# Self-attention head outputs packed into two full tiles by DMA, and the first stage reordered

## The chip, the cores and the metric

The kernel runs on one core of one Trainium2 chip. The metric is the device time of one execution in microseconds (us). The kernel before takes 1626.82 us, the median of three runs (1626.52 to 1626.93). The profiler recorded one further execution.

## What is computed

A pre-norm decoder layer over 8 sequences of 256 rows and width 256, all in float32 at the interface:

```python
x = x + attn(layernorm(x))        # causal self-attention: 16 heads of 16; q, k, v, then out @ wo.T
x = x + xattn(layernorm(x), ctx)  # 16 heads over 1601 context rows of 64, low-rank key and value weights
x = x + ffn(layernorm(x))         # bitlinear: gate (sigmoid) * up, then down; activations quantised per row
```

The change touches the last step of self-attention:

```python
out = jnp.einsum('bhqk,bkhd->bqhd', att, v).reshape(B, S, HIDDEN)   # 16 heads x 16 = 256 columns
return out @ wo.T
```

## The kernel before

The core's five instruction streams (TensorE "PE", VectorE "DVE", ScalarE "ACT", GpSimd "POOL", and SyncE "SP", which issues every DMA) are written out by hand and synchronised by semaphores. Each stream runs in program order.

**The main loop.** Cross-attention is the bulk of the work. Batch b is cut into four quarters q of four heads, and each quarter into 13 steps t, one for each tile of 128 context rows. So a batch has 52 steps, numbered n = 13q + t. In each step PE makes two score halves (lines 1603 and 1604), some of 32 chunks for the next quarter's row maxima (line 1586), and at four of the 13 steps three or four context products at once (line 1613). ACT exponentiates the scores (line 939), POOL and DVE add up the probabilities, and DVE reduces the chunks (line 1208). A quarter's first scores need its row of maxima: PE transposes it at t = 11 (`max_rows`, line 1593), ACT copies it out, and SP moves it by one 4 KB DMA (`shift_row`, line 477).

**Side work.** While batch b's cross-attention runs, self-attention of batch b + 1 (`a_side`) and the rest of batch b - 1 (`d_side`: out projection, feed-forward) are threaded into the steps. The plans of lines 131 to 141 say at which step n a piece is done on each engine. Within a step the `d_side` pieces come ahead of the `a_side` pieces. The pieces use two PSUM banks, `p_side` 0 and 1, in a fixed order, so each piece waits until the piece before it in its bank has been read.

**Self-attention's output.** The 16 heads go in four groups g of four. `att_v` (lines 1446, 1447) writes head 4g + hl to partitions 32 hl to 32 hl + 31 of a bank: 16 rows of a head, then 16 rows of zeros, since `vs` has its values padded to 32 columns. ACT copies the bank to `attT[:, g, :]` (pieces `pv0` to `pv3`, at steps 18, 23, 28 and 33). The piece `op` (step 34, line 1495) multiplies by `woP`, `wo` transposed and padded with zero rows in the same way: for each of two row tiles it accumulates over the four groups, eight matmuls. Then DVE adds the residual and takes statistics (`op`, line 1122), POOL makes the scales (`lnb`, step 35, lines 604 to 610), ACT normalises (`x2`, step 36, line 793) and PE transposes (`x2T`, step 37, line 1504). The context keys of the next batch are transposed by the pieces `k0`, `k1` (step 33) and `k2`, `k3` (step 35; line 1513); the quantised input of the feed-forward is rounded by ACT (`xq`, step 35) and transposed by PE (`x3T`, step 38, line 1537).

**SP's stream** in a batch: in each quarter `inverses` (the sums of the quarter before, lines 484 to 490), in quarter 0 `spread` (16 DMAs of 128 KB for the next batch's keys and queries, line 471), in quarter 2 `load_x` and `load_kv`, and at the end of each quarter `shift_row`.

**The first stage** has no cross-attention to hide in. It loads and transposes weights, runs self-attention of batch 0 in slots 0 to 26 (`FIRST_PE`, `FIRST_ACT`, `FIRST_DVE`), folds the cross-attention weights of eight head pairs (`fold(hp, stage)`: stage 1 of pair hp in slot 3hp + 1, stages 0 and 2 in slot 3hp + 3, stage 3 in slot 3hp + 5), and quantises and transposes three feed-forward matrices (`ff_quantise` on POOL, lines 736 to 740; `ff_transposes` on PE, line 1701, at slots 8, 13 and 18). Within a slot the self-attention pieces come first, then the folds, then the feed-forward transposes. `wo` is loaded by two DMAs whose runs are 64 bytes long (line 532), into a tile that POOL has set to zero. From slot 21 on, the queries and the 32 chunks of the first quarter are made.

## Time and profile before

| | |
|---|---|
| median of three runs | 1626.82 us |
| the profiled execution | 1625.73 us, its span 1623.9 us |
| PE | 1518.0 us busy, 93% |
| POOL | 1090.0 us, 67% |
| DVE | 961.4 us, 59% |
| ACT | 873.4 us, 54% |
| mean granted TensorE clock | 0.975 of full |
| DMA queue q1 | 45.14 MB, 15.6% of the 16 engines' span |

The span is the time from the first to the last instruction of the profiled execution. "Busy" counts an engine's own instructions; a matmul's row shows its modelled length, and matmuls overlap, so the distance between the starts of two groups says what the first one cost. A float32 matmul shows as two rows. "Idle before" is the time in which the engine waited, with what ended the wait. "SPq" rows are the issue of a DMA by SP, not its transfer.

### The profile page before, as it was taken

The numbers are of one execution on the slowest core, as the hardware profiler recorded it, in microseconds if no ns is written. First come the engines' busy times: TensorE is split into PE (matmuls) and PEld (weight loads), VectorE is DVE, ScalarE is ACT, GpSimd is POOL, SyncE is SP. The second block draws the span as 40 slices with busy tenths as digits, with TensorE's granted clock in tenths as the row PEclk, the third lists the DMA queues.
The fourth block names the chain that finished last, engine by engine and source line by source line (L and its number), as shares of the span: only waits on it lengthen the run. The fifth ranks groups of instructions, "written<-read, shape, count | busy, mean of one in ns | idle before, by whom it ended". The sixth has DMA issues, their size and how long they took to land.

```text
span 1623.9 us, 23484 instructions
## 1 busy us (share of the span) xinstructions
PE 1518.0 (93%) x7664; PEld 929.1 (57%) x7678; DVE 961.4 (59%) x1883; ACT 873.4 (54%) x1932; POOL 1090.0 (67%) x1023
## 2 busy tenths in 40 slices
PE   4788999999999999999999999999999999999996
PEld 3454556566665655556665655556665656556543
DVE  2233466565766566666666576656667576666635
ACT  2452357554765466554755466555665466554453
POOL 1450387678867787567867788568867787666771
PEclk9797799999999999999999999999999999999998
DMA  7630220004000310004000410004000400000000
GB/s 143 137 89 6 38 32 8 24 7 60 8 24 8 49 25 8 17 14 59 8 25 8 58 15 22 4 14 59 8 24 14 57 10 8 4 18 3 13 7 14
DMA packets 77460, 46.64 MB, mean 29 GB/s; under 512 B 41372, under 2 KB 73116, under 8 KB 77340
## 3 DMA queue, kind: packets, MB, share of 16 engines
q1 hardware_dynamic: 77340, 45.14, 15.6%
q8 instruction: 63, 1.03, 0.3%
q14 instruction: 57, 0.47, 0.1%
HBM read 25.86 MB, written 2.22 MB: 17 GB/s over the span
## 4 chain that ended last, share of the span: by engine, by line
PE 76%; issue 8%; DVE 7%; ACT 3%; POOL 2%; DMA 2%; SPq 1%; DVEq 0%; ACTq 0%; POOLq 0%
PE p_pv L1613 22%; PE p_mx L1586 11%; PE p_sc L1603 10%; PE p_sc L1604 9%; DVE pmax L1208 3%; PE p_mx L1575 3%; PE p_side L1527 3%; PE p_side L1437 2%; PE p_side L1466 2%; PE p_mx L1622 1%; PE p_side L1495 1%; PE p_side L1428 1%; DMA lent<-attT 1%; ACT probs L939 1%; ACT ps L807 1%
## 5 line engine op out<-in xcount | busy, mean ns | idle before, releaser
L1208 DVE TENSOR_REDUCE pmax<-p_mx 128x1 f32<-128x402 f32 x1024 | 544.2, 569 | 386.9 <-PE p_mx L1586 375.1
L679 POOL TENSOR_TENSOR acc<-acc,probs 128x512 f32<-128x512 f32 x512 | 639.3, 1279 | 73.8 <-ACT probs L939 72.3
L939 ACT ACTIVATE probs<-p_sc 128x512 f32<-128x512 f32 (+1 forms) x832 | 471.8, 596 | 355.5 <-PE p_sc L1604 347.1
L1613 PE MATMUL p_pv<-probs,kv 128*64 128x512 f32 (+1 forms) x1664 | 386.7, 601 | 0.0
L1603 PE MATMUL p_sc<-Q,K 128*128 128x512 f32 (+1 forms) x832 | 365.9, 440 | 7.9 <-ACT probs L939 6.3
L1586 PE MATMUL p_mx<-K,Q 128*128 128x402 f32 x1024 | 330.6, 371 | 15.3 <-DVE pmax L1208 11.4
L1604 PE MATMUL p_sc<-Q,K 128*128 128x512 f32 (+1 forms) x832 | 328.7, 395 | 0.0
L1586 PEld LDWEIGHTS p_mx<-K,Q 128*128 128x128 f32 x1024 | 184.6, 190 | 188.4 <-issue 111.8
L1613 PEld LDWEIGHTS p_pv<-probs,kv 128*64 128x64 f32 (+1 forms) x1664 | 108.3, 137 | 207.7 <-issue 181.9
L648 POOL TENSOR_TENSOR ps<-ps,s_inv 128x512 f32<-128x512 f32 x96 | 119.3, 1243 | 132.4 <-DVE s_inv L1117 131.8
L1603 PEld LDWEIGHTS p_sc<-Q,K 128*128 128x128 f32 (+1 forms) x832 | 153.6, 185 | 58.5 <-ACT probs L939 23.4
L1604 PEld LDWEIGHTS p_sc<-Q,K 128*128 128x128 f32 (+1 forms) x832 | 154.4, 186 | 8.5
L1228 DVE TENSOR_TENSOR acc<-acc,probs 128x1024 f32<-128x1024 f32 (+1 forms) x95 | 136.4, 1435 | 12.0 <-POOL acc L679 7.0
L807 ACT ACTIVATE ps<-p_side,s_nm 128x128 f32<-128x128 f32 (+1 forms) x256 | 104.3, 420 | 34.4 <-DVE s_nm L1108 34.4
L788 ACT ACTIVATE pT<-p_side 128x512 f32<-128x512 f32 (+2 forms) x105 | 62.3, 593 | 83.1 <-PE p_side L1437 81.2
L1108 DVE TENSOR_REDUCE s_nm<-p_side 128x2 f32<-128x512 f32 (+1 forms) x96 | 65.9, 686 | 52.2 <-PE p_side L1429 51.4
L654 POOL CAST Q<-Q 64x1024 fp32r<-64x1024 f32 x32 | 33.0, 1030 | 94.7 <-ACT Q L788 94.7
L676 POOL TENSOR_TENSOR acc<-probs 128x512 f32<-128x512 f32 x64 | 79.9, 1266 | 7.5 <-ACT probs L939 7.5
L1200 DVE TENSOR_TENSOR Q<-p_mx,Q 64x512 fp32r<-64x512 f32 x64 | 44.1, 690 | 58.9 <-ACT Q L788 57.7
L604 POOL TENSOR_SCALAR ln_vea<-ln_mva 128x2 f32<-128x2 f32 x8 | 1.9, 232 | 109.1 <-DVE ln_mva L1084 105.4
L1428 PE MATMUL p_side<-lent 128*128 128x128 bf16 (+1 forms) x256 | 46.8, 250 | 24.8 <-ACT ps L807 13.1
L1575 PE MATMUL p_mx<-x2T,M 128*128 128x256 f32 x256 | 63.7, 393 | 0.4 <-ACT N L788 0.4
(288 smaller groups left out, 1636.2 us busy)
## 6 DMA issues: line engine op xcount, KB each, us to landing
lent<-attT SPq DMA_DIRECT2D x88, 128.0 KB, 5.3
sums<-r_dram SPq DMA_DIRECT2D x62, 128.0 KB, 2.9
lent<-k_rest SPq DMA_DIRECT2D x40, 128.0 KB, 6.6
kv_in<-in_ctx_dram SPq DMA_DIRECT2D x8, 384.0 KB
x_in<-in_x_dram SPq DMA_DIRECT2D x8, 256.0 KB, 3.5
out_dram<-xn SPq DMA_DIRECT2D x7, 256.0 KB, 2.2
probs<-in_L_xattn_Wq_dram SPq DMA_DIRECT2D x12, 128.0 KB, 2.3
probs<-in_L_xattn_Wo_dram SPq DMA_DIRECT2D x12, 128.0 KB, 2.4
```

Of the source, the lines that this page charges most:

```text
L648: pool.tensor_tensor(v, v, s_inv[:, n, 0:nh].unsqueeze(2).to_broadcast([P, nh, w]), ALU.mult).then_inc(s_norm, 1)
L676: pool.tensor_tensor(a[:, cs], probs[:, slot(b, q, 0), cs], probs[:, slot(b, q, 1), cs], ALU.add).then_inc(add_pool[s], 1)
L679: pool.tensor_tensor(a[:, cs], a[:, cs], probs[:, slot(b, q, t), cs], ALU.add).then_inc(add_pool[s], 1)
L807: ins = act.activation(ps[n % 2][:, j * w:(j + 1) * w], a_bank(f"s{n}")[:, j * w:(j + 1) * w], ACT.Exp, bias=s_nm[:, n, j:j + 1], accum_ou ...
L939: act.activation(probs[0:m, slot(b, q, t), s * QC:(s + 1) * QC], p_sc[0:m, s, :], ACT.Exp).then_inc(p_ready[s], 1)
L1208: dve.tensor_reduce(pmax[q % 2][:, c // 4, c % 4:c % 4 + 1], m_bank("mx", b, q, c)[:, 0:CH], AX.X, ALU.max).then_inc(m_out[M_BANK["mx", b, ...
L1228: dve.tensor_tensor(a[0:m, :], a[0:m, :], probs[0:m, slot(b, q, t), :], ALU.add).then_inc(add_dve, 1)
L1575: ins = pe.matmul(m_bank("qp", b, q)[:, c * S:(c + 1) * S], M[:, kt, hp * P:(hp + 1) * P], x2T[bp][:, kt, :], start=kt == 0, stop=kt == KT ...
L1586: pe.matmul(m_bank("mx", b, q, c)[:, 0:CH], Q1[q % 2][:, r * P:(r + 1) * P], K1[bp][:, CH_AT[k]:CH_AT[k] + CH], start=True, stop=True).the ...
L1603: pe.matmul(p_sc[0:m, s, :], K1[bp][:, ks], Q1[q % 2][:, cs], start=True, stop=False)
L1604: pe.matmul(p_sc[0:m, s, :], K2[bp][:, ks], Q2[q % 2][:, cs], start=False, stop=True).then_inc(sc_full[s], 1)
L1613: ins = pe.matmul(p_pv[s * DC:(s + 1) * DC, :], kv[bp][0:m, t, 0:DC], probs[0:m, slot(b, q, t), s * QC:(s + 1) * QC], start=t == 0, stop=t ...
```

## The change

- **Packing.** A new tile `attP` holds the 256 head columns without padding: `[128, 2, 256]`. A new step `pack(b, g)` on SP waits for ACT's copy of group g and issues four DMAs, one for each head, each of 16 partitions with 1 KB. In the main loop groups 0 and 1 are packed in quarter 1 and groups 2 and 3 in quarter 2, in each case behind `inverses` and ahead of `load_x`, `load_kv` and `shift_row`.
- **`op`** multiplies `attP` by `woT`, an unpadded transpose of `wo`: four matmuls instead of eight. It waits for all 16 DMAs.
- **Plans.** `op` goes from step 34 to 35 on PE and DVE, `k2` and `k3` from 35 to 34, `x3T` from 38 to 36, and ACT's `xq` from 35 to 34.
- **Opening.** `wo` is loaded by one DMA of whole rows and transposed by four instructions instead of eight; the zeroing of its tile and SP's wait for it are gone.
- **First stage.** In slots 4, 19 and 20 the folds come ahead of the self-attention pieces. The feed-forward transposes move from slots 8, 13, 18 to 10, 15, 20. In slot 21 the first queries are read out ahead of the fold.

```diff
-D_PE = plan(out0=8, out1=9, x3T=38, gu0=40, ...
+D_PE = plan(out0=8, out1=9, x3T=36, gu0=40, ...
...
-D_ACT = plan(x3=13, xq=35, x3T=38, g0=40, ...
+D_ACT = plan(x3=13, xq=34, x3T=36, g0=40, ...
...
-A_DVE = plan(..., k0=33, k1=33, op=34, k2=35, k3=35)
+A_DVE = plan(..., k0=33, k1=33, k2=34, k3=34, op=35)
...
-FF_T_AT = {8: 0, 13: 1, 18: 2}
+FF_T_AT = {10: 0, 15: 1, 20: 2}
+FOLDS_FIRST = (4, 19, 20)
...
+            def pack(b, g):
+
+                if g == 0:
+                    sp.wait_ge(side_full[A_BANK["op"]], a_at(b - 1, "op"))
+                sp.wait_ge(side_out[A_BANK[f"pv{g}"]], a_at(b, f"pv{g}"))
+                for hl in range(4):
+                    row = 64 * (g % 2) + HD * hl
+                    sp.dma_start(attP[row:row + HD, g // 2, :], attT[HP * hl:HP * hl + HD, g, :]).then_inc(att_packed, 16)
...
-            for name, w in (("wq", wq), ("wk", wk), ("wv", wv)):
+            for name, w in (("wq", wq), ("wk", wk), ("wv", wv), ("wo", wo)):
                 sp.dma_start(small_w[name], w.rearrange("(t p) n -> p t n", p=P)).then_inc(w_loaded, 16)
-            sp.wait_ge(cst, 9)
-            for t in range(2):
-                sp.dma_start(small_wo[:, t, :, 0:HD],
-                             wo[t * P:(t + 1) * P, :].rearrange("p (h d) -> p h d", h=NH)).then_inc(w_loaded, 16)
...
             for m in range(1, 3):
                 fold_loads(m + 2)
+                if m == 2:
+                    pack(0, 0)
                 ff_loads(m)
             for hp in range(5, NH // 2):
                 fold_loads(hp)
+                pack(0, hp - 4)
...
+                    if q == 1 and not last(b):
+                        pack(b + 1, 0)
+                        pack(b + 1, 1)
+                    if q == 2 and not last(b):
+                        pack(b + 1, 2)
+                        pack(b + 1, 3)
                     if q == 2 and b + 2 < NB:
                         load_x(b + 2, bp)
                         load_kv(b + 2)
...
             for s in range(SLOTS):
+                if s in FOLDS_FIRST:
+                    for hp, stage in FOLD_AT.get(s, ()):
+                        fold(hp, stage)
                 for name in FIRST_ACT.get(s, ()):
                     a_side(0, 0, name)
-                for hp, stage in FOLD_AT.get(s, ()):
-                    fold(hp, stage)
+                if s == FIRST_QUERIES:
+                    q_highs(0, 0)
+                if s not in FOLDS_FIRST:
+                    for hp, stage in FOLD_AT.get(s, ()):
+                        fold(hp, stage)
...
                 if name == "op":
                     pe.wait_ge(side_out[A_BANK["op"]], a_at(b, "op") - 1)
                     o = a_bank("op")
-                    pe.wait_ge(side_out[A_BANK["pv3"]], a_at(b, "pv3"))
+                    pe.wait_ge(att_packed, at(att_packed, b, 256))
                     for tt in range(TT):
-                        for g in range(4):
-                            ins = pe.matmul(o[:, tt * DM:(tt + 1) * DM], attT[:, g, tt * P:(tt + 1) * P], woP[:, g, :],
-                                            start=g == 0, stop=g == 3)
+                        for kt in range(KT):
+                            ins = pe.matmul(o[:, tt * DM:(tt + 1) * DM], attP[:, kt, tt * P:(tt + 1) * P], woT[:, kt, :],
+                                            start=kt == 0, stop=kt == KT - 1)
```

The PE and DVE loops of the first stage are reordered like ACT's.

## Rows read from the trace of the kernel before

**Rows 1.** Windows: busy us of each engine, granted clock, DMA share, GB/s.

```profile
164.00:168.00 4.00, 4.00 (x9) 1.69 (x8) 0.94 (x2) 0.75 (x2) 0.00 (x0) 0.50 0.00 0
...
400.00:600.00 200.00, 194.00 (x1013) 119.82 (x1018) 129.52 (x260) 118.87 (x266) 150.07 (x142) 1.00 0.14 22
```

**Rows 2.** PE's waits from 0 to 200 us: us in total, times, longest.

```profile
PE p_side L1665 <- DMA acc<-in_L_attn_wo_dram: 12.3, 1, 12.3
PE p_side L1428 <- DMA lent<-attT: 11.4, 1, 11.4
PE p_mx L1701 <- POOL ctxT L740: 5.3, 2, 3.0
```

**Rows 3.** Timeline of PE, steps 34 to 39 of one batch: start us, us.

```profile
654.61 3.62 PE L1495 MATMUL p_side<-woP,attT 128*128 128x256 f32 x16
...
659.55 0.66 PE L1513 MATMUL p_side<-ident,kv 128*128 128x128 f32 x5
...
666.37 0.27 PE L1593 MATMUL p_mx<-ident,nmax 128*8 128x128 f32 x1 [0.44 <-DVE nmax L1216]
...
667.87 0.40 PE L1537 MATMUL p_side<-identb,pT 128*128 128x128 bf16 x4
...
669.70 0.59 PE L1603 MATMUL p_sc<-Q,K 128*128 128x512 f32 x1
```

**Rows 4.** Timelines of ACT, DVE and again ACT in the same steps.

```profile
652.13 0.38 ACT L788 ACTIVATE attT<-p_side 128x256 f32<-128x256 f32 x1 [3.73 <-PE p_side L1447]
...
658.33 0.69 DVE L1122 TENSOR_TENSOR x<-p_side,x_in 128x512 f32<-128x512 f32 x1 [2.24 <-PE p_side L1495]
...
662.06 1.08 ACT L793 ACTIVATE xn<-x,ln_nbb,ln_rsb 128x256 f32<-128x256 f32 x2
```

**Rows 5.** DMAs of the page, and line 484: KB, median us to landing; issue ns min/median/max.

```profile
lent<-attT SPq DMA_DIRECT2D x88, 128.0 KB, 5.3
...
s<-sums SPq DMA_DIRECT2D x62, 2.0 KB, 1.8
...
L484 SPq DMA_DIRECT2D s<-sums x62: 500/576/1582, 236.1 to 1561.2; - x62
```

**Rows 6.** The one quarter in the main loop whose first scores waited: SP, then PE.

```profile
1548.81 0.69 SPq L477 DMA_DIRECT2D Q<-nmaxT  x1
...
1550.70 0.48 PE L1603 MATMUL p_sc<-Q,K 128*128 128x512 f32 x1 [1.07 <-DMA Q<-nmaxT]
```

**Rows 7.** The end of quarter 1 in the batch of Rows 3: ACT, SP, PE.

```profile
619.74 0.39 ACT L788 ACTIVATE attT<-p_side 128x256 f32<-128x256 f32 x1 [2.83 <-PE p_side L1447]
...
621.68 0.73 SPq L477 DMA_DIRECT2D Q<-nmaxT  x1
...
624.41 0.58 PE L1603 MATMUL p_sc<-Q,K 128*128 128x512 f32 x1
```

**Rows 8.** First stage: SP's `wo` loads, POOL's fourth quantised half, SP's two next fold loads.

```profile
6.16 3.51 SPq L532 DMA_DIRECT2D acc<-in_L_attn_wo_dram  x2
...
95.29 1.04 POOL L740 TENSOR_SCALAR ctxT<-probs 128x1024 bf16<-128x1024 f32 x1
...
96.74 0.43 SPq L504 DMA_DIRECT2D ctxT<-in_L_xattn_Wq_dram  x1
...
110.53 0.47 SPq L510 DMA_DIRECT2D probs<-in_L_xattn_W_kr_dram  x1
```

**Rows 9.** First stage, from `op` to the chunks: PE (with ACT's query copies between).

```profile
121.25 3.67 PE L1495 MATMUL p_side<-woP,attT 128*128 128x256 f32 x16
...
131.06 1.11 PE L1737 MATMUL p_sc<-x,ctxT 64*128 64x64 f32 x4
...
135.23 2.91 PE L1575 MATMUL p_mx<-x2T,M 128*128 128x256 f32 x8
...
141.30 1.20 ACT L788 ACTIVATE Q<-p_mx 64x512 fp32r<-64x512 f32 x2
...
143.56 3.24 PE L1586 MATMUL p_mx<-K,Q 128*128 128x402 f32 x7 [2.58 <-DVE Q L1200]
```

More of the change, by code:

```diff
@@ L967, in _ @@
                 ins.then_inc(wt_out, 1)
-            act.wait_ge(wt_full, 3)
-            evac(wvT[:, :, :], p_side[:, 0, :]).then_inc(wt_out, 1)
-            for n in range(2):
-                act.wait_ge(wt_full, 4 + n)
-                evac(woP[:, 2 * n:2 * n + 2, :], p_side[:, (3 + n) % 2, :]).then_inc(wt_out, 1)
+            for n, dst in ((2, wvT), (3, woT)):
+                act.wait_ge(wt_full, n + 1)
+                evac(dst[:, :, :], p_side[:, n % 2, :]).then_inc(wt_out, 1)
             def ff_transposed(m):
@@ L1300, in _ @@
             for s in range(SLOTS):
-                for name in FIRST_DVE.get(s, ()):
-                    a_side(0, 0, name)
+                if s not in FOLDS_FIRST:
+                    for name in FIRST_DVE.get(s, ()):
+                        a_side(0, 0, name)
+                if s == FIRST_QUERIES:
+                    q_lows(0, 0)
                 for hp, stage in FOLD_AT.get(s, ()):
@@ L1305, in _ @@
                         fold_first(hp)
-                if s == FIRST_QUERIES:
-                    q_lows(0, 0)
+                if s in FOLDS_FIRST:
+                    for name in FIRST_DVE.get(s, ()):
+                        a_side(0, 0, name)
                 for c in FIRST_CHUNKS.get(s, ()):
@@ L1743, in _ @@
             for s in range(SLOTS):
+                if s in FOLDS_FIRST:
+                    for hp, stage in FOLD_AT.get(s, ()):
+                        fold(hp, stage)
                 for name in FIRST_PE.get(s, ()):
@@ L1754, in _ @@
                         chunk(0, 0, 0, c)
-                for hp, stage in FOLD_AT.get(s, ()):
-                    fold(hp, stage)
+                if s not in FOLDS_FIRST:
+                    for hp, stage in FOLD_AT.get(s, ()):
+                        fold(hp, stage)
                 if s in FF_TOT_AT:
```

41 lines of the change are left out of this document (16 added, 25 removed).

## The prediction

> **What bounds the kernel now.** I read the page's busy shares first, then windows over the span, then PE's waits, and last the timelines of one batch and of the first stage. Two regimes show. In the main loop PE is busy 194 of 200 us at full clock, and no other engine is above 150 [rows 1]: a microsecond of PE work taken out there is worth up to a microsecond, unless a new wait takes its place. The first stage, up to about 181 us, is different. PE waits 12.3 us for the last weight DMA, 11.4 us for the spread of keys and queries and 5.3 us for POOL's quantised weights [rows 2], and late in the stage it works at a granted clock of 0.50, the 1.2 GHz level [rows 1]. What counts there is the chain from engine to engine.
>
> **Part 1, fewer matmuls in `op`.** The sixteen rows of `op` have 3.62 us, or 0.226 us for a row [rows 3]; the last one's end overlaps the next scores, so that these start some 3.3 us after `op`. Eight rows go: 8 x 0.226 = 1.81 us for each batch. Of the eight batches seven have their self-attention in the main loop, so the ceiling there is 7 x 1.81 = 12.7 us.
>
> **Part 2, when the packed data lands.** ACT ends the copy of group 3 at 652.13 + 0.38 = 652.5 [rows 4]. SP is free by then: groups 2 and 3 stand behind `inverses`, and group 2 was copied long before. The trace has no DMA of 16 KB inside SBUF. The nearest rows are the 2 KB copy with 1.8 us to landing and 0.58 us of issue, and the 128 KB spread with 5.3 us [rows 5]; the 4 KB row of maxima is usable 1550.70 - 1548.81 = 1.89 us after its issue starts [rows 6]. I take 1.9 us, because a piece of 16 descriptors is nearest to the small ones, and keep 5.3 us as the other end. So the last of four issues starts at 652.6 + 3 x 0.6 = 654.4 and lands at 656.3. The Trainium skill ("DMA: Bandwidth & Descriptors", Anatomy of one DMA) gives a DMA about 2.0 us of fixed cost, and its rules for kernel authors say to coalesce many small transfers, as under 64 KB one pays mostly overhead; that speaks against sixteen transfers of 16 KB. The 1.8 and 1.9 us of the rows agree with the fixed part. If that overhead were paid in series by the chain, the case would be the slower rival below.
>
> PE gets to the new place of `op` (end of step 35) at 656.7 to 656.9: step 34's scores end at 654.61, `k2` and `k3` take 0.5 to 0.66, and step 35's scores what is left of 659.55 - 654.61 = 4.94 us after the old `op`'s 3.3, that is 1.6 [rows 3]. There is a second condition. `op` uses bank 0 behind `k2`, and DVE reads `k2` only after its three chunk maxima and after ACT's copy, which now stands behind `xq`; I put that at 656.9. So `op` waits about 0.2 us, runs 1.64 us and ends at 658.6.
>
> **Part 3, the pieces that follow.** The chain from DVE's residual add to the end of ACT's normalisation is 658.33 to 663.14, 4.8 us [rows 4]. From 658.7 it would be done by 663.5, early enough for the transpose. But ACT now has `x3T` ahead of `x2` in step 36, and PE makes `x3T` only at the end of step 36, behind three context products: about 663.7 in the new order. So ACT reads `x3T` until 664.4, normalises until 665.5, and then has step 37's exponentials until 666.5. PE's `x2T` waits until 665.5, some 0.4 us, and step 38's second half waits for the exponentials. On the other side `x3T` (0.23 us from start to start) leaves step 38 and fills part of the 0.44 us in which PE waits for the maxima [rows 3]. With all of that the next quarter starts at about 668.75 instead of 669.70: a gain of 0.95 us out of 1.81. The row of maxima is issued at 666.8 and usable at 668.7, just in time.
>
> **Part 4, `shift_row` behind the packing.** In quarter 1 group 1 is copied at 620.13, and the row of maxima was issued at 621.68 with 2.73 us to the scores that need it [rows 7]. Of those 2.73 it needs 1.89 [rows 6], so it has 0.84 us to spare. Four issues of 0.6 hold SP until 622.75 at most: the issue is 1.1 us late and the scores wait about 0.3 us. Behind SP's wait for group 1 stands nothing but this row. In quarter 2 the loads of x and of the context are issued some 7 us later, at about 655. They are used in the next batch, so this costs nothing, unless their transfer is still running when the row of maxima goes out 11 us later.
>
> The net gain in a batch is 0.95 - 0.28 = 0.67 us. Batch 0 of the main loop has no `xq` and `x3T`, so about 1.4 us stays there. Sum: 6 x 0.67 + 1.4 = **5.4 us**. The bounds are 12.7 above (no wait bites) and, with the 1.14 us of new waits at twice that size, 7 x 0.47 = 3 us of loss below.
>
> **Part 5, the opening.** Two `wo` issues took 3.51 us from 6.16 [rows 8] and the last landed at 12.3 [rows 2]. One load of whole rows should land at about 11.1, and four transposes and one copy fewer save another 1.0 us. So keys and queries are spread 2.2 us earlier. The spread itself is bound by the DMA engines and keeps its length.
>
> **Part 6, the attention part of the first stage.** Fold (1, 1), as long at the low clock as fold (5, 3)'s 4.2 us [rows 9], goes into the 11.4 us wait. This gains little at first, since the first scores then wait for their own maximum and exponentials, and the next fold now meets the low clock. The feed-forward transposes two slots later are worth more: PE's 5.3 us of waiting for POOL [rows 2] held back the scores behind them, and these in turn held back POOL's next quantised half. The fourth quantised half was done at 95.29 + 1.04 = 96.3 [rows 8]. I take off 2.2 us for the opening, 3.0 for the longest of those waits, 2.2 for the first set of transposes, which no longer stands before the scores of slots 9 and 10, and 1.4 (an estimate) for the turns of DVE and ACT that waited behind it: 87.5.
>
> **Part 7, the first `op`.** Here the packing costs. SP's stream becomes: two feed-forward loads (the second waits for that quantised half), fold loads 5, pack 1, fold loads 6, pack 2, fold loads 7, pack 3. Fold loads 5 and 6 took 96.74 to 111.0, 14.3 us, and began 0.4 us after that quantised half [rows 8]. With the third set at 7.2 and three packs of 2.4 that is 28.7 us; the last piece lands 1.9 us after its issue starts, 1.3 after SP is done. From 87.9 on this gives 118. PE, 9 us earlier by part 6, would be there by 112 and waits some 6 us, in which its clock falls. So `op` starts at 118 against 121.25 [rows 9]; had part 6 brought nothing it would start at 127.
>
> Behind `op`: before, 22.3 us to the first chunk [rows 9]. That held fold (5, 3) for 4.2 us between the transpose and the queries (131.06 to 135.23) and 3.2 us in which the queries waited behind ACT's fold copies (138.1 to 141.30) [rows 9]. Both come out of the chain. The third set of feed-forward transposes comes in. New chain: `op` 3.6 (half the rows, at half the clock), 0.4 to DVE, 4.8 to the normalised rows, 1.0 transpose, 2.3 feed-forward transposes, 2.9 queries, 2.3 to the first chunk: 17.3 us. So the chunks start at 135.5 instead of 143.56: **8.0 us** of gain, with bounds of 14 (the clock comes back early) and -1 (part 6 brings nothing: 127 + 17.3 = 144.3). The chunks and last folds keep their 37 us.
>
> **The sum.** 5.4 + 8.0 = 13.4 us. The profiled execution took 1625.73 us, its span 1623.9 and 1.8 around it; 1625.73 - 13.4 = 1612.3. It lies 1.1 below the median of the runs shown, so for the median I say 1626.8 - 13.4 = **1613.4 us**. The terms leave 1607 to 1620.
>
> **Rivals.** (a) *The matmul time passes in full*: the waits of parts 2 to 4 are hidden, as PE's 6 idle us in 200 [rows 1] may shift rather than add, and the first stage gives 12: 1626.8 - 12.7 - 12 = 1602. Against it: three margins that I work out at under 1 us. (b) *The first stage gives nothing*, since SP's queue there sets `op` and the walk over the slots was too kind: 1626.8 - 5.4 = 1621.5. (c) *Both are used up*: (b), and 0.7 us more of new waits in each batch: 1626.5. (d) *Slower*: the packed pieces land like the spread, at 5.3 us or, queued behind one another, some more, not like the small copies. `op` then starts at 654.4 + 5.3 = 659.7 or later, and PE, in order, stands before it 2.8 us longer with its scores queued behind: 7 x 2.8 + 3.4 in the first stage = 23, 1636.4. It decides from 13.4 / 8 = 1.7 us of extra wait for each `op` on, that is, from a landing time of 4.2 us. For it speaks only the size of the spread's figure, against it that each piece has a sixteenth of the descriptors. (e) *The clock stays up*: the last folds of the stage, about 17 us at 0.50, run at full clock, since PE has less idle time before them: up to 9 us more, 1604.4. The Trainium skill ("TensorE: Matmul & The Clock Gate", Why this matters for your kernels) says to leave no idle gaps between bursts, as a gap drops the clock and steady work brings it back. The trace bears out the first half; but it also has 0.50 where PE's busy time is 4.00 of 4.00 us [rows 1], in which DVE paces the chunks. That the change doesn't do what it says can be left out: the matmuls are counted by the code.
>
> **Chances.** My forecast 0.42, (a) 0.15, (e) 0.07, (b) 0.14, (c) 0.10, (d) 0.12. A difference of 0.2%, 3.25 us, is about what a measurement of this kernel can tell from no change. Faster by more: 0.42 + 0.15 + 0.07 + most of (b), 0.75. Within: the rest of (b) and nearly all of (c), 0.13. Slower: 0.12. For 8 in 10 the range leaves out the far part of (a) and most of (d): 1600 to 1628.
>
> **What would show each step.** Part 1: eight rows of `op` at about 0.23 us. Part 2: PE's idle time before `op` under 0.5 us, and 1.8 to 2.1 us from issue to landing of the pieces. Part 3: PE waiting for ACT before `x2T`. Part 4: a wait of 0.1 to 0.5 us for the row of maxima at the start of quarter 2. Part 6: the quantised half at about 87.5. Part 7: PE waiting for the packed data before the first `op` for several us, and chunks from about 135.5. The prediction is wrong if a pack lands late, if the walk of part 6 fails, or if a stretch with another clock level is longer or shorter.

## The result, and the profile after

The changed kernel takes **1607.53 us** in the median of 4 runs (1606.41 to 1608.26), the kernel before beside it 1626.67 us: a ratio of 0.9904 with a 95% interval of 0.9879 to 0.9929. That is 19.1 us faster, where 13.4 were forecast; 1613.4 was 5.9 us too high and the range holds the result. In profiled executions 1625.73 became 1606.41 us, and the span 1623.9 became 1604.5. Measured again on another chip, the two kernels' medians are 1605.96 us (e12, four runs) and 1621.42 us (seven runs), 15.5 us apart: the size of the gain depends on which executions of the kernel before it is set against, as e8 shows.

Three marks divide a span: the first chunk of the first stage, the first scores behind it, and the end. Before they lie at 143.56, 180.98 and 1623.9 us, after at 138.20, 168.39 and 1604.5. So of 19.4 us, 5.4 come ahead of the first chunk (forecast 8.0), **7.2 between first chunk and first scores** (37.4 became 30.2; forecast none) and 6.8 in the main loop (1442.9 became 1436.1; forecast 5.4).

The waits of TensorE (PE) from 0 to 200 us, in the kernel after (us in total, times, longest); they answer to [rows 2]:

```profile
PE p_side L1688 <- DMA acc<-in_L_attn_wo_dram: 11.0, 1, 11.0
...
PE p_side L1518 <- DMA attP<-attT: 6.9, 1, 6.9
```

The 5.3 us of waiting for POOL have gone and 6.9 us for the packed data have come. The next view is the timeline of PE in the first stage, which answers to [rows 9], with POOL's quantised half and SP's last packing between (start us, us; [rows 8]):

```profile
88.05 1.05 POOL L756 TENSOR_SCALAR ctxT<-probs 128x1024 bf16<-128x1024 f32 x1
...
115.98 2.44 SPq L483 DMA_DIRECT2D attP<-attT  x4
...
119.79 3.75 PE L1518 MATMUL p_side<-woT,attP 128*128 128x256 f32 x8 [6.93 <-DMA attP<-attT]
...
132.88 1.96 PE L1598 MATMUL p_mx<-x2T,M 128*128 128x256 f32 x8 [0.73 <-issue]
...
138.20 0.79 PE L1609 MATMUL p_mx<-K,Q 128*128 128x402 f32 x3 [0.51 <-issue]
...
168.39 0.77 PE L1626 MATMUL p_sc<-Q,K 128*128 128x512 f32 x1 [0.57 <-issue]
```

Packing 3 ends its issues at 118.42 and `op` starts 1.37 us later, by when PE has stood for 6.93 us. The windows show where the 7.2 us of the second stretch are (busy us of each engine, granted clock, DMA share, GB/s); these lines are from the kernel after:

```profile
140.00:144.00 4.00, 3.94 (x14) 1.83 (x13) 2.32 (x6) 1.20 (x4) 0.00 (x0) 1.00 0.00 0
...
156.00:160.00 4.00, 3.73 (x11) 2.00 (x11) 4.00 (x9) 0.00 (x0) 0.00 (x0) 0.95 0.00 0
160.00:164.00 4.00, 3.60 (x10) 1.58 (x9) 0.49 (x2) 0.67 (x3) 0.00 (x0) 0.50 0.02 4
```

and these from the kernel before:

```profile
144.00:148.00 4.00, 3.93 (x9) 2.01 (x9) 3.48 (x7) 0.00 (x0) 0.00 (x0) 0.50 0.00 0
...
152.00:156.00 4.00, 3.91 (x12) 2.04 (x13) 2.80 (x6) 0.00 (x0) 0.00 (x0) 0.77 0.00 0
156.00:160.00 4.00, 4.00 (x12) 2.19 (x11) 1.64 (x4) 0.66 (x2) 0.00 (x0) 0.50 0.00 0
```

After, the chunks run at a granted clock of 1.00 (2.4 GHz) until nearly 160 us; before, they start at 0.50 (1.2 GHz), come to 0.77 at most up to 156 and are at 0.50 again from there on. In the main loop PE is as full as before, busy 193.28 of the 200 us from 400 on.

Steps 34 to 38 of one batch, timeline of all engines after, which answers to [rows 3] and [rows 4]:

```profile
638.96 0.48 PE L1626 MATMUL p_sc<-Q,K 128*128 128x512 f32 x1
...
642.74 1.99 PE L1518 MATMUL p_side<-woT,attP 128*128 128x256 f32 x8
...
649.16 0.40 PE L1560 MATMUL p_side<-identb,pT 128*128 128x128 bf16 x4
...
649.60 0.60 ACT L804 ACTIVATE pT<-p_side 128x512 bf16<-128x512 bf16 x1 [3.11 <-PE p_side L1560]
...
650.09 1.08 ACT L809 ACTIVATE xn<-x,ln_nbb,ln_rsb 128x256 f32<-128x256 f32 x2
...
651.31 0.63 PE L1527 MATMUL p_side<-ident,xn 128*128 128x128 f32 x4 [0.36 <-ACT xn L809]
...
652.31 0.68 SPq L489 DMA_DIRECT2D Q<-nmaxT  x1
...
654.45 0.59 PE L1626 MATMUL p_sc<-Q,K 128*128 128x512 f32 x1
```

From step 34's first scores to the next quarter's, 638.96 to 654.45, are 15.49 us. Before they were 16.66, from the row that is shown next to the 669.70 of [rows 3]: a gain of 1.17 us. (PE's timeline in the kernel before.)

```profile
653.04 0.48 PE L1603 MATMUL p_sc<-Q,K 128*128 128x512 f32 x1
```

ACT takes `x3T` first and normalises behind it, and the transposes of x2 wait 0.36 us for that.

The end of quarter 1, SP and PE after, answers to [rows 7]:

```profile
606.01 2.40 SPq L483 DMA_DIRECT2D attP<-attT  x4
...
608.52 0.68 SPq L489 DMA_DIRECT2D Q<-nmaxT  x1
...
610.40 0.47 PE L1626 MATMUL p_sc<-Q,K 128*128 128x512 f32 x1
```

ACT has copied the group at 605.99. The four pieces then hold SP for 2.4 us, the row of maxima goes out behind them, and the scores start 1.88 us after its issue, which is the row's whole way to use (1.89 in [rows 6]). They come as soon as the row is there, 0.14 us later behind the queries than before. The page gives 128 of these transfers with 16 KB and 1.8 us to landing:

```profile
attP<-attT SPq DMA_DIRECT2D x128, 16.0 KB, 1.8
```

From batch to batch the row of maxima of one quarter is issued every 181.5 us before and every 180.5 us after: 1.06 us a batch, as the mean of four batches.

### The profile page after: what moved, and what is told of

It reads as the page before. It is cut to its first block, busy times and chain, and to the rows that moved or that the text cites. A ratio compares the mean times of both kernels' runs of the same rounds, so it can differ in the third digit from the quotient of the medians.

```text
span 1604.5 us, 23482 instructions
## 1 busy us (share of the span) xinstructions
PE 1500.9 (94%) x7596; PEld 911.7 (57%) x7610; DVE 969.9 (60%) x1883; ACT 871.5 (54%) x1931; POOL 1090.3 (68%) x1022
## 3 DMA queue, kind: packets, MB, share of 16 engines
q8 instruction: 63, 1.03, 0.3%
## 4 chain that ended last, share of the span: by engine, by line
PE 75%; issue 8%; DVE 7%; ACT 4%; DMA 3%; SPq 3%; POOL 1%; DVEq 0%; ACTq 0%; POOLq 0%
PE p_pv L1636 22%; PE p_mx L1609 11%; PE p_sc L1626 10%; PE p_sc L1627 9%; DVE pmax L1227 3%; PE p_mx L1598 3%; PE p_side L1460 2%; PE p_side L1550 2%; SPq L474 2%; DMA lent<-attT 2%; PE p_side L1489 2%; PE p_mx L1645 2%; PE p_side L1451 1%; ACT ps L823 1%; ACT probs L955 1%
## 5 line engine op out<-in xcount | busy, mean ns | idle before, releaser
L1247 DVE TENSOR_TENSOR acc<-acc,probs 128x1024 f32<-128x1024 f32 (+1 forms) x95 | 143.2, 1507 | 14.0 <-POOL acc L695 9.2
```

The lines of the kernel that those rows point to most:

```text
L1247: dve.tensor_tensor(a[0:m, :], a[0:m, :], probs[0:m, slot(b, q, t), :], ALU.add).then_inc(add_dve, 1)
```

## The experiments

All marks below are from the profiled execution of each kernel; the last column is its span less the first scores, which I call the main loop. The ratio is to the kernel before on the same chip, whose median was 1625.8 us beside e1 to e4, 1621.9 beside e5 to e8 and 1621.4 beside e9 to e12, with single runs from 1617.4 to 1627.6. Two comparisons of single profiles need care. Kernels with the same main loop (after, e1, e3, e10, e12) have it at 1435.1 to 1437.0 us, and e9 and e11 at 1430.3 and 1433.0, so the interval from batch to batch is the surer measure. And kernels whose code is the same in the first stage (after, e4 to e7, e12) have their first chunk at 138.20 to 144.28 us.

| kernel | median us (range, runs) | ratio, 95% interval | first chunk | first scores | main loop |
|---|---|---|---|---|---|
| before | 1626.67 (1620.81-1626.93, 4) | | 143.56 | 180.98 | 1442.9 |
| after | 1607.53 (1606.41-1608.26, 4) | 0.9904, 0.9879-0.9929 | 138.20 | 168.39 | 1436.1 |
| e1 packing only | 1618.74 (1611.78-1623.57, 6) | 0.9961, 0.9934-0.9989 | 145.15 | 176.89 | 1435.2 |
| e2 order only | 1611.26 (1605.82-1612.81, 4) | 0.9901, 0.9875-0.9928 | 137.13 | 166.81 | 1444.2 |
| e3 last packing early | 1598.10 (1597.39-1602.68, 4) | 0.9837, 0.9817-0.9858 | 129.85 | 160.32 | 1435.3 |
| e4 `op` twice | 1619.48 (1618.55-1621.96, 7) | 0.9966, 0.9953-0.9980 | 138.39 | 168.58 | 1448.8 |
| e5 x3T at 38 | 1606.23 (1600.86-1611.36, 4) | 0.9890, 0.9857-0.9923 | 141.97 | 172.29 | 1431.1 |
| e6 group 1 later | 1612.33 (1611.62-1613.56, 4) | 0.9929, 0.9906-0.9951 | 144.28 | 176.14 | 1435.6 |
| e7 four more transfers | 1635.10 (1629.71-1635.75, 7) | 1.0065, 1.0045-1.0085 | 140.80 | 170.84 | 1462.6 |
| e8 before again | 1617.85 (1 run) | | 140.85 | 172.66 | 1443.4 |
| e9 e3 and e5 together | 1596.38 (1593.29-1600.35, 4) | 0.9851, 0.9829-0.9872 | 130.42 | 161.13 | 1430.3 |
| e10 first wait filled | 1612.50 (1611.87-1613.06, 4) | 0.9942, 0.9927-0.9957 | 144.17 | 174.04 | 1437.0 |
| e11 e9, second wait filled | 1595.84 (1593.07-1596.85, 4) | 0.9836, 0.9820-0.9853 | 130.38 | 160.95 | 1433.0 |
| e12 after again | 1605.96 (1605.42-1607.61, 4) | 0.9903, 0.9888-0.9919 | 138.47 | 168.44 | 1435.1 |

### e1: the packing without the new order

```diff
-FF_T_AT = {10: 0, 15: 1, 20: 2}
-FOLDS_FIRST = (4, 19, 20)
+FF_T_AT = {8: 0, 13: 1, 18: 2}
+FOLDS_FIRST = ()
```

with the reads of the queries behind the folds again, as before.

> The kernel after with the first stage in its old order (folds, feed-forward transposes and query reads where they were); packing, plans and opening are kept. Theory A (my parts 6 and 7): in the first stage the packing alone is a loss, since SP issues three fold loads and three packs behind POOL's fourth quantised half, which is now about 94 instead of 83 us: the first op at about 125, the first chunk some 20 us later, at 145 to 147, so the first stage is 2 to 4 us longer than in the kernel before and only the main loop gains 7: 1621 to 1624. Rival B: the new order matters little and packing and opening bring the first-stage gain as well: 1608 to 1612.

The median is 1618.74 us, 2 to 5 us under theory A's range, with single runs from 1611.78 to 1623.57. The whole gain of the main loop is here (1435.2 against 1442.9 us, 7.7), and a batch lasts 180.4 us. The first `op` starts at 125.86 us, behind a wait of 7.80 us for the packed data, 4.6 us later than in the kernel before. The first chunk comes at 145.15, where the prediction had 144.3 for the case that part 6 brings nothing, and the fourth quantised half is done at 93.9, 4.8 us later than in the changed kernel. So without the new order the first stage does lose by the packing: 1.6 us to the first chunk against one execution of the kernel before, 4.3 against the other (e8).

### e2: the new order without the packing

The kernel before with the two constants and the four moves of the change (folds of slots 4, 19 and 20 first, feed-forward transposes two slots later, reads of the queries ahead of the folds); `op` keeps its eight matmuls and step 34.

> The kernel before with the new order of the first stage alone (no packing, padded op, old plans, old wo loads). Theory A: the first op no longer waits for a DMA and starts when PE gets to it, at about 114; the first chunk follows 17 us later, at 131 to 133 instead of 143.6; the main loop keeps its 1442.9 us from the first scores on. With the low clock in the last part of the first stage this gives 1626.7 - 11 = 1616, and with the clock up there 7 less, 1609. Rival B (the order is worth only what the packing makes it worth): 1622 or more.

1611.26 us: of the change's two halves the order is the larger. First chunk at 137.13 and first scores at 166.81, both 1 to 2 us *earlier* than in the full change, and a main loop as long as before (1444.2). Theory A had the first chunk at 131 to 133: `op` came as it said, at 115.95, but from there to the chunk are 21.2 us, not 17, with the transposes of x2 waiting 2.84 us and the queries at the low clock (3.75 us). Set beside e1 this divides the result: **the main loop's gain is the packing's, the first stage's is the order's**. That the packing costs something in the first stage (1.1 to 1.6 us in these two profiles) is not clear of the 6 us by which profiles of the same first-stage code differ.

### e3: the last packing ahead of the last fold loads

```diff
             for hp in range(5, NH // 2):
+                if hp == NH // 2 - 1:
+                    pack(0, hp - 4)
                 fold_loads(hp)
-                pack(0, hp - 4)
+                if hp < NH // 2 - 1:
+                    pack(0, hp - 4)
```

> The kernel after with one line moved in the first stage: the pack of group 3 stands ahead of fold loads 7 on SP, not behind. PE waits 6.9 us for it now. Theory A: SP's queue is all that holds the first op; it starts at about 113 instead of 119.8, its matmuls run at full clock (1.9 us instead of 3.6), the third fold set is loaded 2.4 us later and still in time: 1607.5 - 7 to 9 = 1599 to 1601. Rival B: something else ends last at once (POOL's third feed-forward matrix, or fold 7's loads) and half of it or more is given back: 1603 to 1606. Rival C: the low clock only comes later, and part of the gain goes that way: 1601 to 1605.

**1598.10 us**, 9.4 us under the changed kernel. SP issues eight pieces in a row, and PE meets `op` with nothing to wait for (timelines of SP and PE in e3):

```profile
105.14 4.98 SPq L483 DMA_DIRECT2D attP<-attT  x8
...
111.73 1.99 PE L1521 MATMUL p_side<-woT,attP 128*128 128x256 f32 x8
...
118.94 0.66 PE L1530 MATMUL p_side<-ident,xn 128*128 128x128 f32 x4 [2.84 <-DVE K L1153]
...
122.61 3.75 PE L1601 MATMUL p_mx<-x2T,M 128*128 128x256 f32 x8 [0.73 <-issue]
```

`op` starts 8.1 us earlier than in the changed kernel (111.73 against 119.79), the first chunk 8.35 us earlier. What held it was not when the data was there or how fast the pieces fly, but the thirteen fold loads ahead of them in SP's queue, 7.1 us from 108.91 on in the changed kernel, which nothing needed that early. Rival C has a part in it too: `op` now runs in 1.99 us in place of 3.75, but the queries, 1.96 us in the changed kernel, take 3.75.

### e4: `op` twice in the main loop

```diff
-                    for tt in range(TT):
+                    for tt in (0, 1, 0, 1) if b else (0, 1):
```

The output projection of batches 1 to 7 is computed twice into the same place.

> The kernel after with the four matmuls of op made twice in the main loop (same operands, same result), so that op has again the number of matmuls it had before, in its new place. Theory A (my part 1: PE time in the main loop passes in full): 7 x 1.81 = 12.7 us more, 1620. Rival B (my part 3: at this place a part of PE's time is hidden, since x2T and the next exponentials wait for ACT, not PE): each batch 1.2 to 1.6 us more, 1616 to 1619; or, if ACT's chain moves with op, 12.7 as in A. Rival C: hidden for the most part: under 1612.

The main loop grows from 1436.1 to 1448.8 us: 12.7, which is 7 x 1.81. The surer measure is a little lower: the row of maxima comes every 182.12 us, 1.63 more than in the changed kernel. So **nine tenths or more of PE's time are passed on** where nothing else is added. The price of a row of matmul was about right, and the question is which new waits came with the removal.

### e5: x3T back at step 38

```diff
-D_PE = plan(out0=8, out1=9, x3T=36, gu0=40, ...
+D_PE = plan(out0=8, out1=9, x3T=38, gu0=40, ...
-D_ACT = plan(x3=13, xq=34, x3T=36, g0=40, ...
+D_ACT = plan(x3=13, xq=35, x3T=38, g0=40, ...
```

> The kernel after with x3T back at step 38 and xq back at step 35. Theory A (my part 3): the early x3T holds ACT from step 36's exponentials until PE has made it, so x2T waits 0.3 to 0.4 us for ACT in six batches. Back in its old place this wait is gone, PE waits for the maxima again (0.44 us) and x3T costs its 0.23 us in step 38: net 0.2 to 0.4 us less in each of six batches, 1605.5 to 1607 against 1607.5, and a main loop 1 to 2.5 us under 1436.1. Rival B (the early x3T fills a gap that is worth more than the wait): 0.2 us more in a batch, 1608 to 1609.

The main loop is 1431.1 us, 5.0 under the changed kernel's, and a batch lasts 179.87 us instead of 180.49. In the timeline of PE the transposes of x2 no longer wait, and x3T comes behind them:

```profile
641.62 0.48 PE L1626 MATMUL p_sc<-Q,K 128*128 128x512 f32 x1
...
653.37 0.62 PE L1527 MATMUL p_side<-ident,xn 128*128 128x128 f32 x4
...
654.75 0.40 PE L1560 MATMUL p_side<-identb,pT 128*128 128x128 bf16 x4
...
656.59 0.59 PE L1626 MATMUL p_sc<-Q,K 128*128 128x512 f32 x1
```

641.62 to 656.59 are 14.97 us, 0.52 less than the changed kernel's 15.49. The edit moves two pieces, though, and both count. With `x3T` back, the transposes of x2 lose their 0.36 us of waiting. With `xq` back, ACT reads `k2` out sooner, and `op` waits less for DVE's copy of it: 1.9 us in seven waits, 3.5 in the changed kernel (what `op` waited for, in e5: us, times):

```profile
  DVE K L1150: 1.9, 7
```

That is 0.2 us a batch. So part 3's wait for ACT (0.4 us forecast) is there, but e5 doesn't measure the place of `x3T` alone: the two moves together are worth 0.62 us a batch, and 4.0 to 5.0 us of main loop beside the changed kernel's two profiles (1435.1 and 1436.1). The total shows little of it: the median, taken on another chip, is 1.3 us lower, with runs from 1600.86 to 1611.36. In the profiled execution the first stage came 3.9 us later to its first scores, with the same code.

### e6: group 1 packed a quarter later

```diff
                         pack(b + 1, 0)
-                        pack(b + 1, 1)
                     if q == 2 and not last(b):
+                        pack(b + 1, 1)
                         pack(b + 1, 2)
```

> The kernel after with group 1 packed at the head of quarter 2, behind inverses, not in quarter 1 ahead of the row of maxima. Theory A (my part 4): the row is issued when ACT has it, 0.8 us sooner, and the scores at the start of quarter 2 come 0.14 us sooner: 7 x 0.14 = 1 us less in the main loop. SP is done with groups 1 and 2 just when group 3 is ready, so op stays where it is. Rival B: the third pack in quarter 2 makes group 3 late; every 0.6 us of it is a wait of PE before op: up to 4 us more in seven batches.

Both theories hold in part. From the row of maxima at the end of quarter 0 to that at the end of quarter 1 the time falls from 46.07 to 45.08 us (608.52 - 562.45 against 614.22 - 569.14), since the four issues no longer stand before it. Only a little of this 1.0 us reaches PE, as the row had most of it to spare: from the first scores of quarter 1 to those of quarter 2 are 45.53 us in the changed kernel and 45.39 here, 0.14 less, as theory A has it. But group 3 then lands later, and PE waits for the packed data in front of `op` (its waits from 400 to 1300 us in e6; in the kernel after the same line has 0.4 us, once):

```profile
PE p_side L1518 <- DMA attP<-attT: 2.9, 4, 1.1
```

A batch lasts 180.73 us, 0.24 more than in the changed kernel. So rival B outweighs theory A, by a small amount. The main loop comes to the same length (1435.6), and what the profile has above the changed kernel's lies in the first stage, whose code is the same (the median is 4.8 us higher). The first window is from the kernel after, the second from e6:

```profile
60.00:80.00 20.00, 18.91 (x139) 10.97 (x137) 9.69 (x23) 13.61 (x46) 17.17 (x18) 1.00 0.40 117
60.00:80.00 20.00, 18.91 (x119) 11.15 (x118) 7.79 (x20) 11.69 (x39) 14.80 (x16) 0.86 0.39 115
```

PE is as busy in both, at a lower granted clock in e6: there it stays at 0.50 until 64 us, in the changed kernel until 56. The fourth quantised half is then 4.2 us later (93.3 against 89.1), the first `op` 4.6 and the first chunk 6.1. Why the clock came back later in e6 no run shows.

### e7: four more transfers ahead of the row of maxima

```diff
+                if b and g == 1:
+                    for hl in range(4):
+                        sp.dma_start(attX[HD * hl:HD * hl + HD, :], attT[HP * hl:HP * hl + HD, g, :]).then_inc(att_extra, 16)
```

`op` of these batches waits for the extra copies too; they have landed some 30 us before.

> The kernel after with four more DMAs of 16 KB behind group 1's in quarter 1 of the seven batches of the main loop, which copy the group a second time, into a tile that nobody reads. Theory A (my part 4: the margin of the row of maxima is used up, and SP's queue sets the scores from here on): the row is issued 4 x 0.61 = 2.4 us later, PE waits for it 2.4 us longer in each batch: 17 us more, 1624 to 1625. Rival B: the stall lets DVE and ACT catch up and other waits shrink: 1.5 to 2 us for each batch, 1618 to 1621. Rival C (the margin is larger than I think): 0 to 0.5 us for each batch, 1607 to 1611.

The main loop grows by 26.5 us, 3.8 a batch (3.6 from batch to batch, 184.10 us against 180.49), where the issue time of four pieces is 2.49. The timeline of SP and PE at the end of a quarter 1 shows both terms:

```profile
802.12 2.49 SPq L488 DMA_DIRECT2D attX<-attT  x4
...
804.71 0.68 SPq L494 DMA_DIRECT2D Q<-nmaxT  x1
...
806.60 0.48 PE L1633 MATMUL p_sc<-Q,K 128*128 128x512 f32 x1 [2.32 <-issue]
...
808.51 0.77 PE L1633 MATMUL p_sc<-Q,K 128*128 128x512 f32 x1
...
810.50 3.85 PE L1643 MATMUL p_pv<-probs,kv 128*64 128x512 f32 x16
```

The row is again usable 1.89 us after its issue, so PE stands 2.32 us. Behind that the scores take 0.77 us, where they take 0.50 in the changed kernel, and the window 808 to 812 has a granted clock of 0.63:

```profile
808.00:812.00 4.00, 4.00 (x18) 2.23 (x17) 2.07 (x3) 3.57 (x11) 2.33 (x3) 0.63 0.02 4
```

From the quarter's first scores to its context products are 3.90 us (806.60 to 810.50) against 2.62 in the changed kernel (790.85 to 793.47). So this batch loses 2.3 us of waiting and 1.3 us or more of clock. Theory A had only the first.

The clock doesn't fall each time. PE stands 2.3 to 2.6 us in all seven batches (16.6 us in total), and in the four us behind that the granted clock is 0.57 to 0.62 in five of them, but 1.00 in the two at 263 and 624 us:

```profile
623.74 0.47 PE L1633 MATMUL p_sc<-Q,K 128*128 128x512 f32 x1 [2.32 <-issue]
...
624.00:628.00 4.00, 4.00 (x24) 2.06 (x25) 1.80 (x3) 3.24 (x6) 1.20 (x2) 1.00 0.00 0
```

Timed from one row of maxima to the same row of the next batch, the batches without the fall are 2.4 and 3.3 us longer than the changed kernel's, the four with it 4.0 to 4.4. So the standstill costs its own 2.3 us each time, and one to two us more where the clock fell behind it.

### e8: the kernel before, once more

> The kernel before once more, for its profile. In its first profile the stretch from the first chunk to the first scores took 37.4 us, of which 20 us at a granted clock of 0.50. Theory A (the clock's level in this stretch varies from execution to execution of the same kernel): with the clock up for longer, the stretch takes 30 to 32 us and the run is 5 to 8 us shorter, at 1618 to 1621; all other stretches stay within 1 us. Rival B (the order of the work sets the clock here): 37 to 38 us again in whichever execution, and 1626.

In this execution, whose PE timeline has these two marks, the stretch from chunks to scores is 31.8 us, not 37.4:

```profile
140.85 3.49 PE L1586 MATMUL p_mx<-K,Q 128*128 128x402 f32 x7 [2.58 <-DVE Q L1200]
...
172.66 0.77 PE L1603 MATMUL p_sc<-Q,K 128*128 128x512 f32 x1 [0.54 <-issue]
```

and its windows have 1.00 where the first execution of the same kernel had 0.77 and 0.50:

```profile
152.00:156.00 4.00, 3.60 (x16) 1.97 (x15) 2.83 (x6) 0.66 (x2) 0.00 (x0) 1.00 0.02 4
156.00:160.00 4.00, 3.70 (x15) 1.44 (x13) 1.68 (x5) 1.51 (x4) 0.00 (x0) 1.00 0.00 0
```

So 5.6 of the 7.2 us lie between two executions of one kernel. Theory A missed one thing: the stretch ahead of the chunks isn't the same to 1 us either, the first chunk comes 2.7 us earlier here (140.85 against 143.56). The main loop is the same to 0.5 us (1443.4 and 1442.9). The gain of the change over this execution is 11.6 us of span: 2.7 ahead of the first chunk, 1.6 up to the first scores and 7.3 in the main loop.

### e9 and e12: both improvements together, beside the changed kernel

e9 has the edits of e3 and e5 in one kernel; e12 is the changed kernel.

> The changed kernel with two edits: the last group of the first batch is packed ahead of the fold loads of the last projection, and the transposes of x3T stand at step 38 again instead of 36. Theory A (the two act in different places, so they add): the first one alone gave 1598.1, in its opening; the second shortened the main loop from 1436.1 to 1431.1 us; together 1593, a batch every 179.9 us, and a time from first scores to the end of about 1430.5. Rival B (the place of x3T brings nothing to the end, as its own median, 1606.2, was only 1.3 us under the changed kernel's): 1597 to 1598.

> The changed kernel once more, on the chip and between the runs of the three others, as the base that they are compared with. Expected 1606 to 1608.5 with a batch every 180.5 us. If its first stage can fall at either level of the clock as that of the kernel before can (31.8 us from first chunk to first scores in one execution, 37.4 in another), some run lies 4 to 8 us from the others.

e12 gives 1605.96 us (1605.42 to 1607.61), e9 **1596.38** (1593.29 to 1600.35): 9.6 us less, and 25 less than the kernel before on this chip. The main loop of e9's profile is 1430.3 us with a batch every 179.87, as theory A has it. The median is 3 us above its 1593 (the profiled execution had 1593.29), and nearer to rival B's 1597; that the first stage was longer in the other three executions is likely, but they left no profile. Whether the second edit brings its 5 us to the end beside the first the medians can't tell (1.7 us under e3, on another chip). In the profiles of e5 and e9 it is there. No run of e12 lies away from the others: the changed kernel's eight runs, here and above, are all between 1605.42 and 1608.26.

### e10 and e11: the waits filled with matmuls

```diff
                     o = a_bank("op")
+                    if not b:
+                        for _ in range(28):
+                            pe.matmul(o[:, 0:DM], woT[:, 0, 0:P], woT[:, 0, :], start=True, stop=True)
                     pe.wait_ge(att_packed, at(att_packed, b, 256))
```

> The changed kernel with 28 matmuls of 128x256 ahead of TensorE's 6.9 us wait for the fourth group in the first batch. Their results are overwritten by the output projection. Twenty-eight by 0.227 us are 6.4 us, inside the wait. Theory A (the chain after the wait runs at 1.2 GHz because TensorE stood still ahead of it): the output projection takes 1.8 to 2.0 us instead of 3.75, the folds behind it 0.65 us a pair instead of 1.11, and the first chunk comes at 135.5 to 136.5 us instead of 138.2; total about 1605 to 1605.5. Rival B (the level has to do with something other than the standstill): the output projection takes 3.75 us all the same, the total stays at 1607.5 or rises a little.

1612.50 us, slower. The expectation had the price wrong: it took the price of a row for that of a matmul, and each of these leaves two rows, so 28 of them take twice the 6.4 us (PE's timeline in e10):

```profile
112.81 12.35 PE L1517 MATMUL p_side<-woT 128*128 128x256 f32 x56
125.00 1.89 PE L1521 MATMUL p_side<-woT,attP 128*128 128x256 f32 x8
...
132.10 1.11 PE L1530 MATMUL p_side<-ident,xn 128*128 128x128 f32 x4 [2.83 <-DVE K L1150]
...
136.22 3.75 PE L1601 MATMUL p_mx<-x2T,M 128*128 128x256 f32 x8 [0.73 <-issue]
```

`op` starts 5.2 us late. But it takes 1.89 us and not 3.75, as theory A said. And yet the way from `op` to the first chunk is no shorter, 19.2 us against 18.4: PE is done sooner and stands 2.83 us for DVE instead of 0.94, and behind that it is at 1.2 GHz (the transposes of x2 take 1.11 us, the queries 3.75 in place of 1.96). The queries' level doesn't hang on this standstill alone, though: in e7, whose first stage has the changed kernel's code, they take 3.75 us behind a standstill of 0.93 (e7's PE timeline):

```profile
132.70 3.75 PE L1605 MATMUL p_mx<-x2T,M 128*128 128x256 f32 x8 [0.74 <-issue]
```

There the clock was still at 0.50 from before `op`; in the changed kernel it was back by 132 us. From `op` to the first chunk the first-stage code of the changed kernel takes 18.4 us in three profiles and 19.9, 20.9 and 21.2 in three others, so the 19.2 us of e10 are neither a gain nor a loss.

e11 fills that second standstill in the kernel of e9, with 12 such matmuls:

```diff
                 if name == "x2T":
+                    if not b:
+                        pe.wait_ge(side_out[A_BANK["op"]], a_at(b, "op"))
+                        for _ in range(12):
+                            pe.matmul(a_bank("op")[:, 0:DM], woT[:, 0, 0:P], woT[:, 0, :], start=True, stop=True)
```

> The kernel of e9 with 12 matmuls of 128x256 (2.7 us) in the one wait that is left in the first batch's chain, between the output projection and the transposes of x2 (2.84 us in e3). Their results are used by nothing. Theory A (that standstill brought the level of 1.2 GHz at which the queries ran, 3.75 us): the queries take 1.9 to 2.0 us, the first chunk comes 1.8 to 2.5 us earlier than in e9, total 1591. Rival B: the queries still take 3.75 us, or the lower level comes later in the chunks and takes the gain back: total as e9 or up to 3 us above it.

```profile
116.37 5.45 PE L1528 MATMUL p_side<-woT 128*128 128x256 f32 x24
...
125.06 1.97 PE L1605 MATMUL p_mx<-x2T,M 128*128 128x256 f32 x8 [0.73 <-issue]
```

The queries take 1.97 us, 3.75 in e9. The granted clock is 1.00 in every window from 104 to 148 us here, and in e9 it is 0.52 and 0.63 in the two from 120 to 128. The filling lasted 5.45 us in a gap of 2.84, and the first chunk comes at 130.38 against 130.42: the 2.6 us too many ate what the clock gave back. The median, 1595.84, can't be told from e9's. Filling of the gap's own length should leave about 2 us, an estimate from these rows; that wasn't tried.

## Why the prediction was right, and where not

**Parts 1 to 4, the main loop: right in mechanism, 5.4 forecast and 6.8 measured.** Eight rows of `op` are 1.81 us by the forecast, and 1.63 to 1.81 by e4. The forecast left 0.67 us of it net, the traces 1.06. Each step is in the profile: pieces land after 1.8 us (1.9 taken; 5.3 was the other end); PE's wait before `op` is for DVE's read of `k2`, though 0.5 us and not 0.2 (the lines on what `op` waited for, in the kernel after, stand below: us, times; 6.9 of the first are the first stage's, so three batches waited 1.2 us in all for the packed data); the transposes of x2 wait 0.36 us for ACT behind `x3T` (0.4 forecast), and e5 shows that undoing both moves, of `x3T` and `xq`, gives 0.62 us a batch. The terms that were mis-sized are the gain at the end of the batch (0.95 forecast, 1.17 measured) and the late row of maxima (0.28 forecast, 0.14 measured: it goes out at 608.52, 1.0 us after the end of its copy at 607.51). In the batch shown 1.17 - 0.14 are 1.03 us, beside the mean of 1.06. Rival (a), the matmul time in full, isn't this kernel; e5's plan comes near it, with 11.8 of 12.7 us.

```profile
  DMA attP<-attT: 8.1, 4
...
  DVE K L1150: 3.5, 7
```

**Rival (d), late landing, is refuted for the changed kernel.** Its threshold was 4.2 us to landing; 1.8 is the median and 3.7 the longest. The Trainium skill ("DMA: Bandwidth & Descriptors", Anatomy of one DMA) gives about 2.0 us of fixed cost for a DMA that GpSimd issues. The ones here are issued by SP, and land after 1.8 us: near that figure, on another path. The same page's rules for kernel authors say to coalesce small transfers. What they cost here isn't the landing, which overlaps, but 0.6 us of SP for each: e7 shows 3.6 to 3.8 us a batch for four more, and in e6 the row of maxima is issued 1.0 us sooner without the four, of which 0.14 us reach the scores.

**Parts 5 and 6: the opening at 11.0 against 11.1 forecast; the fourth quantised half at 89.1 against 87.5.** The walk was 1.6 us too kind. e1 and e2 show that this part is where the order earns its time (93.9 us with the old order, in e1).

**Part 7: the first `op` at 119.79 against 118, the chunks at 138.20 against 135.5.** 1.6 of the 2.7 us were inherited from part 6. SP's queue was right (pack 3 ends 29 us after the loads 5 begin, 28.7 forecast), the landing too. The chain behind took 18.4 us against 17.3; its feed-forward transposes took 3.2 us until the queries, not 2.3. The gain was 5.4 us where 8.0 were forecast, and only 2.7 beside the kernel before in e8. e3 gets 8.35 us more out of one line of SP's order.

**The step that failed is the last sentence of part 7**, "The chunks and last folds keep their 37 us". They took 30.2. Rival (e) came nearest, with 9 us and a chance of 0.07, but it isn't what happened either: the last folds of the stage, at 160 to 163 us, still run at 0.50, and the higher clock lies in the chunks and folds ahead of them. It should have had more weight, for its premise was in the windows: the 37.4 us were one execution's, with a clock between the levels in the very stretch. The prediction names this sign itself at its end, a stretch with another clock level that is longer or shorter.

e8 shows 31.8 us in the unchanged kernel. So 5.6 of the 7.2 us are a matter of which execution one looks at, and some 1.6 may be the change's. For these there is a trace of a cause. With the old order PE waits 2.58 us right ahead of its first chunks (the row in [rows 9], and the same in e1 and e8), and the first two folds behind them take 1.0 to 1.1 us each, at the low clock. With the new order that wait is 0.51 us and they take 0.59 and 0.65. The 31.7 and 31.8 us of e1 and e8 against the changed kernel's 30.2 fit this, but e6, with the new order, has 31.9, so it isn't proved.

Whether the change also makes the stretch of 37.4 us rarer stays open. None of the twelve profiles of other kernels has it (29.7 to 31.9 us), but e1, with the old order, is among them. The 33 runs of the kernel before fall into two groups, 18 at 1617.4 to 1622.3 us and 15 at 1625.6 to 1627.6; its two profiled executions are one of each kind (1617.85 and 1625.73). The eight runs of the changed kernel lie in one group, 1605.4 to 1608.3. That fits a long stretch in the upper group only, but the other runs left no profile. It also says how to read the result: beside the lower group the gain is some 13 to 14 us, beside the upper one 19.

The errors have opposite signs: -2.6 us ahead of the chunks, +7.2 behind them, +1.4 in the main loop, together the 6 us by which the total was missed. Set against e8 instead they are -5.3, +1.6 and +1.9 us, and the sum, 11.6 for 13.4, would look better than its parts. So that the range holds the result vouches for the main loop's terms, whose steps the traces show, and not for part 7's 8.0 us.

## What to carry to other kernels

Price an issue on the queue that holds it, not in flight: four transfers of 16 KB land after 1.8 us in the median wherever they stood, but each holds SP for 0.6 us, and what stands behind it (a row that the next scores need) or ahead of it (a set of weight loads that nobody needs yet) sets the time. Order the queue by who waits soonest; that one move was worth as much as half of the change. When a PE step is taken out or moved, look at which engine serves two consumers in the same step: `x3T` and `xq` moved forward to fill a gap cost four to five of the twelve us that the removal could give. And before a stretch at a granted clock between the levels is put into a sum as a constant, profile the same kernel twice; the same holds for a gain of a few us that is read from one profile of each kernel.

## What the runs showed of the hardware

- **A standstill of 2.3 us in a full main loop can cost more than itself.** In e7 PE stood 2.3 to 2.6 us seven times. Behind five of them the granted clock of the next four us was 0.57 to 0.62, and the batch lost one to two us more; behind two it stayed at 1.00. The Trainium skill ("TensorE: Matmul & The Clock Gate", Why this matters for your kernels) says to leave no idle gaps between bursts of matmuls; the five agree with it, at 2.3 us already.
- **Holding the clock up may only move the fall.** In e10 `op` ran at 2.4 GHz (1.89 us, not 3.75), and the time that it saved became a longer wait for DVE (2.83 us, not 0.94), behind which the clock was at 0.50. In e11, with that wait filled, the clock stayed at 1.00 until 148 us, and was at 0.50 from 152 us on, as in e9.
- **The granted clock of one stretch differs between executions of the same kernel**: 0.50 to 0.77 at 144 to 160 us in one, 0.72 to 1.00 in the other, with 5.6 us between them, while the main loops agree to 0.5 us. It differs likewise between kernels whose first stage has the same code: at 60 to 80 us 1.00 in the kernel after, 0.86 in e6.
- **A float32 matmul of 128x256 costs twice the price of a row**: 28 of them left 56 rows and took 12.35 us in e10, where 6.4 were expected.
